# Adaptive-norm block with linear attention and experts: router work moved between VectorE and GpSimd in the drain

### What does this kernel compute?

```python
logits = xf @ gate_w.T + lb_bias
scores = jax.nn.sigmoid(logits)
topw, topi = jax.lax.top_k(scores, 2)
topw = topw / (topw.sum(-1, keepdims=True) + 1e-08)
for e in range(8):
    m = topi == e
    sel = m.any(axis=-1)
    cnt = m.sum()
    wmean = (topw * m).sum() / jnp.maximum(cnt, 1)
    y = _mlp(xf, expert_gate_w[e], expert_up_w[e], expert_down_w[e])
    out = out + jnp.where(sel[:, None], y * wmean, 0)
out = out + _mlp(x, shared_gate_w, shared_up_w, shared_down_w)
```

### What was edited?

The addition of the logits' bias for part 0 goes from VectorE to GpSimd. The low parts of the expert weights go from GpSimd to VectorE, which reads the transposed weights from PSUM, so that ScalarE's copies of them to SBUF fall away. The choice among equal scores works on bf16 tiles, and the selection is stored as 0 and 1 instead of -1 and 0. The sum of the two selections of part 0, and the products of selections and weights with their sum for all chunks, go to GpSimd, in its program ahead of the first low part of hidden values. The steps that normalise the weights and the sums that give the counts and totals are re-ordered around the first two hidden products. On TensorE the transposes of the first choices go behind the first unit's gate and up products, and the fill matmuls of the fifth drain step are left out.

```diff
         gl = {i: sr(f"gl{i}", [P, NCH * E]) for i in (0, 1, 4, 2, 3)}
         gm = sr("gm", [P, 6, NCH])
-        sel_m1 = sr("sel_m1", [P, NCH * E], BF16)
+        sel = sr("sel", [P, 3, NCH * E], BF16)
+        tied = sr("tied", [P, NCH * E], BF16)
+        first = sr("first", [P, 2, NCH], BF16)
+        order_h = sr("order_h", [P, E], BF16)
         tot = sr("tot", [P, 2 * E])
...
-        w_raw = kv[:].rearrange("p a (b d) -> p (a b) d", d=2 * P)
...
                     step(b, c)
             for c in range(CPB):
                 step(B, c)
-                if c == 3:
-                    pool.wait_ge(s["whi_done"], 1)
-                    for k, (lo, hi) in enumerate(((gw_lo, gw_hi), (uw_lo, uw_hi))):
-                        nc.gpsimd.tensor_tensor(lo[:, SH, :], w_raw[:, SH, ts(k, P)], hi[:, SH, :].bitcast(F32),
-                                                ALU.subtract).then_inc(s["wlo_done"], 1)
-                    nc.gpsimd.tensor_tensor(dw_lo[:, SH, :], dw[:, SH, :], dw_hi[:, SH, :].bitcast(F32),
-                                            ALU.subtract).then_inc(s["wlo_done"], 1)
-                if c in (4, 5):
-                    lo, hi = ((gw_lo, gw_hi), (uw_lo, uw_hi))[c - 4]
-                    pool.wait_ge(s["whi_done"], c - 2)
-                    nc.gpsimd.tensor_tensor(lo[:, 0:SH, :], w_raw[:, 0:SH, ts(c - 4, P)], hi[:, 0:SH, :].bitcast(F32),
-                                            ALU.subtract).then_inc(s["wlo_done"], 1)
-
+                if c == 0:
+                    n1 = PARTS[1]
+                    pool.wait_ge(s["logits_done"], n1)
+                    pool.wait_ge(w2_loaded, 16 + 16 * 3 * UNITS)
+                    nc.gpsimd.tensor_tensor(gl[0][:, 0:n1 * E].rearrange("p (n e) -> p n e", e=E),
+                                            logits[:, 0:n1 * E].rearrange("p (n e) -> p n e", e=E),
+                                            lb_bc[:].rearrange("p (o e) -> p o e", o=1).broadcast_to([P, n1, E]),
+                                            ALU.add).then_inc(s["lb_added"], 1)
+            pool.wait_ge(s["router"], CHOICE_OPS - 2)
+            nc.gpsimd.tensor_tensor(sel[:, 2, 0:PARTS[1] * E], sel[:, 0, 0:PARTS[1] * E], sel[:, 1, 0:PARTS[1] * E],
+                                    ALU.add).then_inc(s["sel_early"], 1)
+
+            pool.wait_ge(s["wT_ps"], 3)
+            pool.wait_ge(s["weights_done"], 4)
+            for i in (0, 1):
+                nc.gpsimd.tensor_tensor(gl[2 + i][:].rearrange("p (n e) -> p n e", e=E),
+                                        sel[:, i, :].rearrange("p (n e) -> p n e", e=E),
+                                        gm[:, i, :].rearrange("p (n o) -> p n o", o=1).broadcast_to([P, NCH, E]),
+                                        ALU.mult).then_inc(s["products"], 1)
+            pool.wait_ge(s["products"], 2)
+            nc.gpsimd.tensor_tensor(gl[4][:], gl[2][:], gl[3][:], ALU.add).then_inc(s["products"], 1)
...
                 if c == 4:
                     pe.wait_ge(s["norm_done"], NCH)
                     expert_weights(ps_c[2], [(2, u) for u in range(SH)])
-                if c >= 4:
-                    pe.wait_ge(s["whi_done"], 1)
+                if c >= 5:
+                    pe.wait_ge(s["wlo_done"], 3)
                     keep_busy(ps_c[0], 3)
...
 
             def choices_T(part, lo, hi):
 
-                pe.wait_ge(s["sel_done"], part + 1)
+                pe.wait_ge(s["sel_early"], 1)
+                if part == 1:
+                    pe.wait_ge(s["sel_last"], 1)
                 for g in range(lo, hi):
-                    last = nc.tensor.transpose(ps_m[:].bitcast(BF16)[:, ts(g, P)],
-                                               sel_m1[:, ts(g, P)], ident_b[:])
+                    last = nc.tensor.transpose(ps_m[:].bitcast(BF16)[:, ts(g, P)], sel[:, 2, ts(g, P)], ident_b[:])
                 last.then_inc(s["selT_ps"], 1)
 
+            gate_up(0, 0, 0)
             choices_T(0, 0, GROUPS - 1)
-            gate_up(0, 0, 0)
             gate_up(1, 1, 0)
             gate_up(2, 2, 0)
...
                     if first_row and i == 1:
 
                         keep_busy(ps_x, 5)
-                        pe.wait_ge(s["router"], ROUTER_OPS)
+                        pe.wait_ge(s["sums_done"], 2)
                         pe.wait_ge(s["selT_done"], 2)
                         mm(ps_m[:, 0:2 * E], ones_f[:], tot[:], start=True, stop=True).then_inc(s["tot_ps"], 1)
...
                     step(b, c)
             def exp_of(part):
 
-                act.wait_ge(s["router"], part * (CHOICE_OPS - 1) + 1)
+                if part == 0:
+                    act.wait_ge(s["lb_added"], 1)
+                else:
+                    act.wait_ge(s["router"], CHOICE_OPS - 1)
                 cols = slice(PARTS[part] * E, PARTS[part + 1] * E)
                 A(gl[1][:, cols], gl[0][:, cols], ACT.Exp, scale=-1.0).then_inc(s["logits_exp"], 1)
 
                     exp_of(0)
                 if c == 3:
                     act.wait_ge(s["wT_ps"], 1)
-                    A(w_raw[:, SH, :], ps_c[0][:, 0:2 * P], ACT.Copy)
-                    A(dw[:, SH, :], ps_c[0][:, 2 * P:3 * P], ACT.Copy)
                     A(gw_hi[:, SH, :], ps_c[0][:, 0:P], ACT.Copy)
                     A(uw_hi[:, SH, :], ps_c[0][:, P:2 * P], ACT.Copy)
                     A(dw_hi[:, SH, :], ps_c[0][:, 2 * P:3 * P], ACT.Copy).then_inc(s["whi_done"], 1)
                 if c in (4, 5):
                     bank_, hi = ((ps_c[1], gw_hi), (ps_s, uw_hi))[c - 4]
                     act.wait_ge(s["wT_ps"], c - 2)
-                    A(w_raw[:, 0:SH, (c - 4) * P:(c - 3) * P], bank_[:].rearrange("p (u d) -> p u d", d=P), ACT.Copy)
                     A(hi[:, 0:SH, :].rearrange("p u d -> p (u d)"), bank_[:], ACT.Copy).then_inc(s["whi_done"], 1)
...
-                order_b = order[:].rearrange("p (o e) -> p o e", o=1).broadcast_to(size)
-                sel = sel_m1[:, n0 * E:n1 * E]
+                order_b = order_h[:].rearrange("p (o e) -> p o e", o=1).broadcast_to(size)
+                tied_ = tied[:, n0 * E:n1 * E].rearrange("p (n e) -> p n e", e=E)
+
+                def one(i):
+                    return sel[:, i, n0 * E:n1 * E].rearrange("p (n e) -> p n e", e=E)
+
+                def at_first(i):
+                    return first[:, i, n0:n1]
+
                 if k == 0:
                     dve.wait_ge(s["logits_done"], n1)
                     made(V.tensor_tensor(g(0), logits[:, n0 * E:n1 * E].rearrange("p (n e) -> p n e", e=E),
                                          lb_bc[:].rearrange("p (o e) -> p o e", o=1).broadcast_to(size), ALU.add))
                     return
...
                 if k in (3, 9):
-                    made(V.tensor_tensor(g(4), g(0), over_e(k // 8), ALU.is_equal))
+                    made(V.tensor_tensor(tied_, g(0), over_e(k // 8), ALU.is_equal))
                 if k in (4, 10):
-                    made(V.tensor_tensor(g(4), g(4), order_b, ALU.mult))
+                    made(V.tensor_tensor(tied_, tied_, order_b, ALU.mult))
                 if k in (5, 11):
-                    made(V.tensor_reduce(m(2 + k // 8), g(4), AX_X, ALU.max))
+                    made(V.tensor_reduce(at_first(k // 8), tied_, AX_X, ALU.max))
                 if k in (6, 12):
-                    dve.wait_ge(s["wT_ps"], 1 + k // 6)
-                    made(V.tensor_tensor(g(2 + k // 8), g(4), over_e(2 + k // 8), ALU.is_equal))
+                    made(V.tensor_tensor(one(k // 8), tied_, at_first(k // 8).rearrange("p (n o) -> p n o", o=1)
+                                         .broadcast_to(size), ALU.is_equal))
                 if k == 7:
-                    made(V.scalar_tensor_tensor(out=g(0), in0=g(2), scalar=ABOVE, in1=g(0), op0=ALU.mult,
+                    made(V.scalar_tensor_tensor(out=g(0), in0=one(0), scalar=ABOVE, in1=g(0), op0=ALU.mult,
                                                 op1=ALU.add))
                 if k == 13:
-                    V.scalar_tensor_tensor(out=sel.rearrange("p (n e) -> p n e", e=E), in0=g(2), scalar=-1.0,
-                                           in1=g(3), op0=ALU.add, op1=ALU.add).then_inc(s["sel_done"], 1)
-                    dve.wait_ge(s["sel_done"], part + 1)
-                if k == 14:
-                    made(V.reciprocal(gm[:, 0:2, n0:n1], gm[:, 0:2, n0:n1]))
-                if k == 15:
-                    made(V.scalar_tensor_tensor(out=m(4), in0=m(0), scalar=1e-8, in1=m(1), op0=ALU.add, op1=ALU.add))
-                if k == 16:
-                    made(V.reciprocal(m(5), m(4)))
-                if k == 17:
-                    made(V.tensor_tensor(gm[:, 0:2, n0:n1], gm[:, 0:2, n0:n1],
-                                         gm[:, 5:6, n0:n1].broadcast_to([P, 2, n1 - n0]), ALU.mult))
-                if k == 18:
-                    for i in (0, 1):
-                        made(V.tensor_tensor(g(2 + i), g(2 + i), over_e(i), ALU.mult))
-                if k == 19:
```

(103 more changed lines are left out.)

### What does the profiler show before the change?

How to read it: one execution, slowest core, us unless ns; L and a number is a source line. 1 busy time by engine, 2 the same in 40 slices (tenths; PEclk the granted TensorE clock), 3 DMA queues, 4 the chain that set the end, 5 groups by cost and what they waited for, 6 DMA issues and landing times.

```text
span 504.1 us, 10266 instructions
## 1 busy us (share of the span) xinstructions
PE 480.9 (95%) x2451; PEld 361.4 (72%) x2454; DVE 419.4 (83%) x1080; ACT 319.3 (63%) x918; POOL 345.0 (68%) x430
## 2 busy tenths in 40 slices
PE   7899999999999999999999977899999999999995
PEld 3567777777777777777777753568888888888883
DVE  7699999999999999999999996875666657565573
ACT  3356777777777777777777655355565565555553
POOL 3687888787887887887878845256655656566653
PEclk9899999999999999999999985999999999999998
DMA  4083101100110111011101102413233332422311
GB/s 137 1 244 88 42 2 42 44 19 27 43 43 3 42 44 44 1 44 44 42 2 44 42 3 80 98 42 64 64 84 74 69 87 62 83 61 65 76 49 42
DMA packets 34340, 27.49 MB, mean 55 GB/s; under 512 B 3547, under 2 KB 30070, under 8 KB 34294
## 3 DMA queue, kind: packets, MB, share of 16 engines
q1 hardware_dynamic: 34294, 26.97, 19.5%
HBM read 14.24 MB, written 4.33 MB: 37 GB/s over the span
## 4 chain that ended last, share of the span: by engine, by line
POOL 43%; PE 33%; issue 21%; DVE 1%; ACT 1%; POOLq 1%; DVEq 0%
POOL kv L428 24%; POOL rstd L409 7%; POOL lo_w L448 5%; PE ps_c L732 2%; PE ps_s L732 2%; PE ps_t L702 2%; PE ps_t L703 2%; PE ps_t L704 2%; PE ps_q L703 2%; PE ps_q L704 2%; PE ps_a L703 2%; PE ps_q L702 2%; PE ps_a L702 2%; PE ps_a L704 2%; PE ps_c L729 2%
## 5 line engine op out<-in xcount | busy, mean ns | idle before, releaser
L497 POOL TENSOR_TENSOR hid_lo<-hid,hid_hi 128x512 fp32r<-128x512 f32 x80 | 103.4, 1293 | 82.5 <-ACT hid_hi L948 79.6
L578 PE MATMUL ps_c<-kv,tri 128*128 128x384 f32 (+1 forms) x384 | 127.2, 451 | 0.0
L428 POOL TENSOR_TENSOR kv<-qk,v_aug 128x1024 f32<-128x1024 f32 x64 | 126.1, 1970 | 1.5 <-DVE qk L1035 1.5
L1043 DVE TENSOR_TENSOR prod<-ps_c,qk 128x384 f32<-128x384 f32 x192 | 98.3, 539 | 0.0
L1086 DVE TENSOR_REDUCE red<-prod 128x144 f32<-128x1152 f32 x64 | 85.0, 1328 | 0.0
L578 PEld LDWEIGHTS ps_c<-kv,tri 128*128 128x128 f32 x384 | 63.6, 191 | 29.6 <-issue 10.5
L948 ACT ACTIVATE hid_hi<-hid 128x512 fp32r<-128x512 f32 x80 | 50.1, 627 | 6.8 <-DVE hid L1278 5.5
L539 PE MATMUL ps_a<-w_qkv,hT 128*128 128x384 f32 x128 | 52.4, 492 | 0.0
L943 ACT ACTIVATE silu_g<-ps_t 128x512 f32<-128x512 f32 x40 | 23.9, 597 | 41.4 <-PE ps_t L704 41.4
L828 ACT ACTIVATE xn<-x_all,nmr,rstd 128x128 f32<-128x128 f32 x64 | 31.6, 493 | 20.0 <-POOL nmr L414 20.0
L839 ACT ACTIVATE v_aug<-ps_a 128x128 f32<-128x128 f32 x64 | 24.9, 389 | 24.9 <-PE ps_a L539 24.7
(11 more groups left out here) (216 smaller groups left out, 1299.9 us busy)
## 6 DMA issues: line engine op xcount, KB each, us to landing
mask<-choices SPq DMA_DIRECT2D x32, 256.0 KB, 5.6
x_all<-in_L_attn_x_dram SPq DMA_DIRECT2D x8, 512.0 KB, 6.6
h_hi<-hi_w SPq DMA_DIRECT2D x16, 256.0 KB, 2.3
h_lo<-lo_w SPq DMA_DIRECT2D x16, 256.0 KB, 2.4
out_dram<-x_all SPq DMA_DIRECT2D x16, 256.0 KB, 2.3
wmod_sb<-in_L_wmod_dram SPq DMA_DIRECT2D x1, 384.0 KB
gl<-L_ffn_expert_gate_w_dram SPq DMA_DIRECT2D x4, 64.0 KB, 2.9
gl<-n_L_ffn_expert_up_w_dram SPq DMA_DIRECT2D x4, 64.0 KB, 2.0
```

The lines of the kernel that those rows point to most:

```text
L428: nc.gpsimd.tensor_tensor(kv[:, c2 % 2, :].rearrange("p (m h d) -> p m h d", h=HEADS, m=HD), k_b.broadcast_to(shape), v_b.broadcast_to(shape),
L497: nc.gpsimd.tensor_tensor(hid_lo[:, j % 2, :], hid[:, j % 2, :], hid_hi[:, j % 2, :].bitcast(F32), ALU.subtract).then_inc(s["lo_done"], 1)
L578: last = mm(ps_c[k][:, 0:w], tri[:], kv[:, c3 % 2, k * BANKW:k * BANKW + w], start=True, stop=True)
L1043: V.tensor_tensor(prod[:, cols].rearrange("p (m x) -> p m x", x=P), ps_c[k][:, 0:BANKW].rearrange("p (m x) -> p m x", x=P), qk[:, c3 % 4, ...
```

### What were the times without the change?

| what | us |
|---|---|
| median of 3 runs | 506.48 (506.12 to 508.31) |
| the profiled execution | 505.79 |
| its span in the profile | 504.1 |
| TensorE busy in it | 480.9 (95%) |
| VectorE busy | 419.4 (83%) |
| ScalarE busy | 319.3 (63%) |
| GpSimd busy | 345.0 (68%) |

### Did it help?

The edit hardly moved the run time (+0.39%).

The changed kernel took 508.99 us (median of 16 runs, 507.16 to 511.28), the one before 506.68 us beside it; the ratio is 1.0039 (95% interval 1.0024 to 1.0054), so some 2.0 us slower. The profiled execution of the changed kernel took 507.89 us, with a span of 506.2 us against 504.1.

What follows compares the result with a forecast made beforehand. Chained engine waits bound the drain and expert start, then TensorE to the end. Earlier factors against a later first low part put totals at 327.9 to 329.4 instead of 326.15: end +0.8 to +3.2 us, 507.9 us, range 505.0 to 510.0.

Steps and rivals of the forecast that it cites:

- its loss: Start of the expert stage: GpSimd makes two products and a sum before the first low part, done at 323.6 instead of 319.89.
- The weighting's price: GpSimd ahead of the first low part: two products and a sum at about 1.3 us each; products perhaps 1.0.
- The gain ahead of it: Attention drain: low parts of weights leave GpSimd, factors about 2.5 us earlier, first gate matmul at 311.3 instead of 313.79.
- The bias addition: On GpSimd in the drain: gives back what it frees on VectorE by delaying the factors of the pair before.
- The transposes of the choices: Behind the first unit (2.9 us): transposes and copy some 0.8, table load 1.28, silu and product 1.3, weights 0.8: 318.4.
- The mis-sized term: the clock: TensorE, first low part to totals: 4.3 us of work, perhaps 1.5 more if five idle microseconds lower its clock.
- the last sum: VectorE ahead of the totals: its sums come some 2.5 us sooner, yet the totals come later.

### Why was the prediction right, and where its terms were off?

The prediction was about 1.4 us slower, at 507.9 us, and most likely within 0.5%. Measured was 0.39% slower (0.24% to 0.54%), about 2.0 us. In the trace the totals, behind which the kernel before and the changed one take the same time, came at 328.46 us, where 327.9 to 329.4 was forecast. That is in part luck: the first gate matmul came 1.8 us earlier than forecast in this trace, and the stretch from the first low part to the totals took 0.8 to 2.3 us more.

**The main cause.** GpSimd works in the order of its program, and the change put the two products of selections and weights and their sum (2.09 and 1.26 us) ahead of the first low part of the hidden values. That low part then ended 6.3 us behind the start of its hidden product instead of 3.2, and TensorE stood still for 4.15 us. With these three operations back on VectorE and all the rest of the change kept, the kernel took 502.84 us beside 505.82 before the change (ratio 0.9930, 0.9908 to 0.9953). The changed kernel's ratio is 1.0039, so these operations' place costs 1.09% or 5.5 us, and the rest of the change gains 3 us. With only their order on GpSimd changed, the first low part ahead of them, it took 504.97 us (ratio 0.9982), 2.9 us less than the changed kernel by the ratios. The prediction had this chain as its loss, and it held.

**The weighting's price.** The three operations were set at 1.3 us each, 3.9 in all, or 3.3 with products at 1.0. They took 3.4 us from the start of the first to the end of the last, so the term was sized well. The Trainium skill (GPSIMD Engine Reference, section 4.1) has GpSimd about twice as slow as VectorE for elementwise operations with two inputs. The trace agrees for the sum, 1.26 us on GpSimd and 0.69 on VectorE when it was put back there.

**The gain ahead of it.** The prediction brought the first gate matmul 2.5 us forward, since GpSimd no longer computes low parts of weights between the statistics of the last chunks and their factors. That stretch fell from 4.2 to 1.8 us. Counted from an earlier anchor, the factors that GpSimd made at 282 us, the last factors came 2.6 us sooner in the changed kernel's trace, and 0.6 to 2.6 us sooner in the five traces that share this part of the program. The first gate matmul came 4.4 us sooner in the changed kernel's trace, and 1.4 to 4.4 us sooner in the four traces without transposes ahead of it. So the step was right in direction and in its middle size. What it did not have is the spread, which goes with the granted clock: between 300 and 310 us that was 0.50 in the kernel before and in the trace with the least gain, and 0.89 and 0.85 in the two with the most. So a part of the 4.4 us goes with the clock, and how much the change gives by itself is not shown.

**The bias addition.** It was said to give back what it frees. The traces bear that out: it takes 1.14 us on GpSimd ahead of the last outer product, and the factors of the next pair come 9.57 us behind those made at 282 us, where it was 8.85. So these factors come 0.7 us later. Undoing it was not tried.

**The transposes of the choices.** Putting them behind the first unit was to cost the chain from unit to weights the copy and the table load. In the changed kernel the first hidden product started 6.0 us behind the first gate matmul, where it was 2.9; the forecast had some 5.6. With the transposes put back alone the hidden product came only 0.7 us sooner, counted from the last factors, because TensorE then waits for the choices and VectorE is still busy with the weights; the kernel took 507.25 us (ratio 1.0013), 1.3 us less than the changed one by the ratios. It is a side cost.

**The mis-sized term: the clock.** From the first low part to the totals the prediction had 4.3 us of work and perhaps 1.5 more for the clock, as a matter of chance. It took 6.6 us: behind the wait the granted clock was 0.56 over the next 7 us, so most of them ran at the lower of its two levels, 1.2 and not 2.4 GHz, and matmuls followed each other at 0.43 us and not at 0.23. With fill matmuls in the wait the clock stayed full, the stretch took 4.8 us, and the kernel took 506.72 us (ratio 1.0019), 1.0 us less than the changed one by the ratios; the intervals allow nothing to 2 us, so the size of this term stays open. The Trainium skill (TensorE: Matmul & The Clock Gate, part 1) says that the gate has two levels and follows how busy TensorE has lately been; the traces agree, with 1.00 where fill kept it busy and 0.56 where it had idled.

**What did not matter.** VectorE had the last sum 4.4 us sooner than before (321.70 against 326.1), and the prediction counted on 2.5; none of it reached the end, since TensorE came to the totals only at 328.46 and VectorE idled 7.09 us for it. Before the change VectorE's chain set that time and TensorE waited 1.15 us; the change moved the limit from one to the other. The mask product in another form changed nothing: from the third low part to the end it is 172.4 and 172.5 us.

### What carries over to other kernels?

An engine with idle time has a price for what is put on it: not the time of the new work but the place in its queue. Before work is moved there, look at which waits on that engine end last behind the new place; here three operations of 3.4 us on an engine that had idled for 6 us held up the one operation that the busiest engine needed next. And a wait of 4 us on TensorE cost here its length and then the low clock behind it, so count the matmuls that follow at both levels.

### What did the runs show of the hardware?

The granted clock falls at different places in the same program. Two runs whose program is the same up to the first low part had a granted clock of 0.89 (the changed kernel) and 0.50 (the first low part ahead of the weighting) between 300 and 310 us:

```profile
300.00:310.00 10.00, 6.70 (x33) 3.83 (x33) 9.00 (x22) 7.55 (x26) 4.30 (x10) 0.89 0.14 52
...
300.00:310.00 10.00, 8.30 (x31) 5.34 (x30) 7.84 (x20) 6.38 (x19) 3.22 (x7) 0.50 0.14 52
```

The ten times of the second range from 503.0 us (mean granted clock 0.983) to 508.91 us (0.967). A single trace of this kernel is thus good for stretches, and a difference of 1 us between times needs many runs.

A short VectorE instruction seems at times to end only with the GpSimd instruction beside it. A cast of 8 columns, which the change put at the start of the drain, took 1.21 us (1.21 to 1.22 in all five traces that have it) and ended at 285.01, as GpSimd's product from 283.02 ended at 284.99:

```profile
283.02 1.97 POOL L429 TENSOR_TENSOR kv<-qk,v_aug 128x1024 f32<-128x1024 f32 x1
...
283.80 1.21 DVE L1283 CAST order_h<-order 128x8 bf16<-128x8 f32 x1
```

The bias addition for the last eight chunks, 64 columns on VectorE, fits that: it took 0.21 to 0.22 us in the three traces in which it started ahead of GpSimd's sum of the selections, and 0.99 us in the two in which it started 0.12 to 0.13 us behind the start of that sum (1.03 us):

```profile
311.49 1.03 POOL L490 TENSOR_TENSOR sel<-sel 128x448 bf16<-128x448 bf16 x1
...
311.62 0.99 DVE L1226 TENSOR_TENSOR gl<-logits,lb_bc 128x64 f32<-128x64 f32 x1 [0.49 <-ACT logits L906]
```

The Trainium skill (GPSIMD Engine Reference, section 8) says that GpSimd shares its SBUF interfaces with VectorE and names the kinds of VectorE instructions that contend. That section does not say for how long one holds the other; that it is to the other's end is a reading of the ends in these traces. It was not tested by a run of its own.
